# Search for row numbers on VectorE instead of an indirect scatter and gather, in a GNN kernel

**Profile.** One profiled execution on the slowest core, in us unless ns is written; L12 is line 12 of the kernel. 1 busy time (PEld: TensorE's weight loads), 2 busy tenths in 40 slices (PEclk: granted clock), 3 DMA queues, 4 the chain that ended last, 5 costly groups with the idle time before them and its releaser, 6 DMA issues. The chain is left out here.

```text
span 2180.8 us, 45773 instructions
## 1 busy us (share of the span) xinstructions
PE 1838.9 (84%) x11647; PEld 1534.5 (70%) x11647; DVE 1504.1 (69%) x5481; ACT 1209.3 (55%) x2859; POOL 1585.8 (73%) x1586
## 2 busy tenths in 40 slices
PE   1999999999999999999756666577777988888884
PEld 1899999999998988989644444455555766666663
DVE  2477777777777777777757676799993666556663
ACT  0556556565565565555446665577773455555554
POOL 2777777777777777777577775777766677777766
PEclk9999999999999999999989999655558999999997
DMA  3556656656656556565457777455553222222210
GB/s 114 161 186 190 205 182 197 205 178 202 197 169 212 181 181 207 173 198 194 143 153 199 198 201 195 126 145 149 146 136 102 61 61 61 62 60 61 58 33 14
DMA packets 347747, 321.22 MB, mean 147 GB/s; under 512 B 79871, under 2 KB 259970, under 8 KB 347268
## 3 DMA queue, kind: packets, MB, share of 16 engines
q1 hardware_dynamic: 293684, 244.75, 34.6%
q0 software_dynamic: 50176, 74.55, 14.4%
q10 hardware_dynamic: 3808, 1.06, 0.2%
HBM read 138.65 MB, written 186.04 MB: 149 GB/s over the span
## 5 line engine op out<-in xcount | busy, mean ns | idle before, releaser
L1049 POOL DMA_INDIRECT gs_l<-y_table,src_row x392 | 397.3, 1013 | 154.9 <-issue 91.2
L1062 PE MATMUL pt_l<-ident,gs_l 128*128 128x128 f32 x392 | 107.1, 365 | 185.2 <-DMA gs_l<-y_table,src_row 184.9
L887 POOL DMA_INDIRECT gs<-in_x_dram,src_idx x196 | 190.1, 970 | 99.3 <-issue 58.8
L1384 POOL DMA_INDIRECT gs_at<-x_table,src_row x196 | 197.0, 1005 | 77.8 <-issue 56.5
L1394 POOL DMA_INDIRECT out_dram<-fin_at,final_to x196 | 199.0, 1016 | 72.4 <-issue 57.8
L907 POOL DMA_INDIRECT src_row<-row_of_node,src_word x196 | 204.1, 1042 | 59.8 <-issue 59.8
L898 POOL DMA_INDIRECT row_of_node<-slot_row,slot_to x196 | 196.2, 1001 | 59.8 <-issue 59.5
L891 POOL DMA_INDIRECT gd<-in_x_dram,dst_idx x196 | 188.0, 959 | 59.8 <-issue 59.8
L1062 PEld LDWEIGHTS pt_l<-ident,gs_l 128*128 128x128 f32 x392 | 48.2, 170 | 257.2 <-issue 131.5
L853 DVE TENSOR_TENSOR u<-ob,cf 128x512 f32<-128x512 f32 x98 | 67.5, 689 | 181.6 <-PE ob L637 177.9
L616 PE MATMUL yb<-MG,r 128*128 128x128 f32 x1568 | 191.0, 275 | 0.0
(11 more groups left out here) (210 smaller groups left out, 5385.3 us busy)
## 6 DMA issues: line engine op xcount, KB each, us to landing
x_in<-in_x_dram SPq DMA_DIRECT2D x98, 256.0 KB
y_table<-y1s SPq DMA_DIRECT2D x98, 256.0 KB
y_table<-y2s SPq DMA_DIRECT2D x98, 256.0 KB, 3.8
x_table<-x1s SPq DMA_DIRECT2D x98, 256.0 KB, 2.1
out_dram<-fins SPq DMA_DIRECT2D x98, 256.0 KB, 3.1
skip_in_l<-skip_rows SPq DMA_DIRECT2D x196, 128.0 KB
dst_wide<-dst_list SPq DMA_DIRECT2D x49, 256.5 KB
y_table<-rows_s SPq DMA_DIRECT2D x98, 128.0 KB
```

Source lines behind the costliest of these rows:

```text
L887: nc.gpsimd.indirect_dma_start(out=gs[h][:, j, :], out_offset=None, in_=a["x"], in_offset=bass.IndirectOffsetOnAxis(ap=m.src_idx[:, col:co ...
L1049: nc.gpsimd.indirect_dma_start(out=gs[q][:, j, :], out_offset=None, in_=src_table, in_offset=bass.IndirectOffsetOnAxis(ap=m.src_row[:, col ...
L1062: last = nc.tensor.transpose(pt[q % 2][:, j * P:(j + 1) * P], gs[q][:, j, :], m.ident[:, :])
L1384: nc.gpsimd.indirect_dma_start(out=gs[q][:, j, :], out_offset=None, in_=m.x1_table, in_offset=bass.IndirectOffsetOnAxis(ap=m.src_row[:, co ...
```

**Old kernel.**

| what | value |
|---|---|
| median of 3 runs | 2168.79 us (2166.89 to 2169.53) |
| the profiled execution | 2182.53 us, its span 2180.8 us |
| busy over the span | PE 84%, PEld 70%, DVE 69%, ACT 55%, POOL 73% |
| L898 POOL, 196 scatters | 196.2 us busy, 1001 ns each, 59.8 us idle before them |
| L907 POOL, 196 gathers | 204.1 us busy, 1042 ns each, 59.8 us idle before them |
| L853 DVE, 98 sums `u<-ob,cf` | 67.5 us busy, 181.6 us idle before them, 177.9 of it for PE L637 |
| L1049 POOL, 392 gathers of the edge layers | 397.3 us busy, 1013 ns each, 154.9 us idle before them |

**Computes.**

```python
# x: 50000 x 128; src, dst: 25000 edges, dst sorted ascending
agg = jax.ops.segment_sum(h[src], dst, num_segments=N)    # three GIN layers, l = 0, 1, 2
z = (1.0 + eps) * h + agg
h = jax.nn.relu(z @ W1 + b1) @ W2 + b2
...
out = jnp.concatenate([x, h1, h2, h3], axis=-1) @ Wf + bf
x1 = layernorm(x + out)
# then edge attention over the same edges (softmax per dst node), x2 = layernorm(x1 + O)
```

**Modification.** The table `row_of_node` goes, with its setting up (iota and store in the preparation), its scatters and its gathers. In its place, the preparation stores `run_ends`, 196 rows of 128 floats: row t holds, for each of the 128 edges of tile t, its dst if that edge is the last of its run, and a number no node has otherwise. In each step of the node stage VectorE counts, for the four columns of sources of the step after next, how many tiles begin at or below the source (`count_tiles`, `pick_tiles`); GpSimd gathers the rows of `run_ends` that this names (four gathers per step, 512 B a row); VectorE matches them against the sources (`match`). This VectorE work stands between the two halves' `add_constant`. After the last match four operations make `src_row` (`find_rows`).

At the end of the node stage GpSimd gathers the first four units of edge layer 1 into buffers of their own (`early`), once the tables are stored; layer 1 starts from these. In the preparation the weight loads that the products need are issued and awaited apart from the others, and operations of TensorE and VectorE change their order. The last step's stores come ahead of the norms of the step before it. TensorE's two edge layers are written out without a loop.

```diff
+EARLY = 4
...
-    m.row_of_node = nc.dram_tensor("row_of_node", (N * WORDS, 1), I32).ap()
+    m.run_ends = nc.dram_tensor("run_ends", (TILES, P), F32).ap()
...
-    m.slot_to = sb("slot_to", [P, TILES], I32)
     m.final_to = sb("final_to", [P, TILES], I32)
-    m.slot_row = sb("slot_row", [P, TILES + WORDS - 1], I32)
-    m.src_word = sb("src_word", [P, TILES], I32)
+    m.src_f = sb("src_f", [P, TILES])
+    m.tile_first = sb("tile_first", [P, TILES])
+    m.slot_pos = sb("slot_pos", [P, P])
...
+    m.early = [sb(f"early{n}", [P, ER, P]) for n in range(EARLY)]
...
-            sp.wait_ge(owned, 1)
-            sp.dma_start(m.row_of_node.rearrange("(p n) c -> p (n c)", p=125),
-                         own.rearrange("p n c -> p (n c)")).then_inc(own_out, 16)
...
-            sp.wait_ge(att_made, 3)
+            sp.wait_ge(ends_ready, 2)
+            sp.dma_start(m.run_ends[0:HI, :], ends[:, 0, :]).then_inc(ends_out, 16)
+            sp.dma_start(m.run_ends[HI:TILES, :], ends[0:LO, 1, :]).then_inc(ends_out, 16)
...
-            sp.wait_ge(own_out, 16)
+            sp.wait_ge(ends_out, 32)
             sp.wait_ge(att_out, 16)
 
-        loads = [
-            (m.W1_0[:, :], a["W1"][0]), (W1[:, 0, :], a["W1"][1]), (W1[:, 1, :], a["W1"][2]),
+        first_loads = [
             (W2[:, :, :], a["W2"].rearrange("l k n -> k l n")),
             (Wf[:, :, :], a["Wf"].rearrange("(l k) n -> k l n", k=P)),
+            (W1[:, 0, :], a["W1"][1]), (W1[:, 1, :], a["W1"][2]),
+            (b2[:, :], a["b2"].rearrange("l k -> k l")),
+        ]
+        loads = [
+            (m.W1_0[:, :], a["W1"][0]),
             (m.Wq[:, :], a["Wq"]), (m.Wk[:, :], a["Wk"]), (m.Wv[:, :], a["Wv"]), (m.Wo[:, :], a["Wo"]),
             (m.b1[:, :], a["b1"].rearrange("l k -> k l")),
-            (b2[:, :], a["b2"].rearrange("l k -> k l")),
             (m.scale[:, :], a["eps"].rearrange("(o l) -> o l", o=1).to_broadcast([P, LAYERS])),
...
+                for dst, src in first_loads:
+                    act.dma_start(dst, src).then_inc(w_first, 16)
                 for dst, src in loads:
                     act.dma_start(dst, src).then_inc(w_in, 16)
...
-            nc.gpsimd.iota(own[:, :, :], pattern=[[1, N // 125], [0, WORDS]], base=0, channel_multiplier=N // 125
-                           ).then_inc(owned, 1)
-            nc.gpsimd.iota(m.slot_row[:, :], pattern=[[P, TILES + WORDS - 1]], base=N, channel_multiplier=1
-                           ).then_inc(iota_done, 1)
             nc.gpsimd.memset(m.ident[:, :], 0.0).then_inc(id_made, 1)
...
+            nc.gpsimd.iota(pos_i[:, :], pattern=[[1, P]], base=N, channel_multiplier=0).then_inc(iota_done, 1)
...
             pe.wait_ge(id_made, 2)
-            pe.wait_ge(w_in, 16 * W_DMAS)
+            pe.wait_ge(w_first, 16 * FIRST_DMAS)
             for l in range(LAYERS):
                 last = nc.tensor.transpose(pW[:, l, :], W2[:, l, :], m.ident[:, :])
             last.then_inc(w2_turned, 1)
-
-            pe.wait_ge(floats, 4)
-            for q in range(4):
-                nc.tensor.transpose(pT[q][:, 0:P], rows_f[:, q, 0, :], m.ident[:, :])
-                last = nc.tensor.transpose(pT[q][:, P:TILES], rows_f[0:LO, q, 1, :], m.ident[0:LO, 0:LO])
-                last.then_inc(turned, 1)
...
-
-            pe.wait_ge(cols_ready, 4)
-            nc.tensor.matmul(pT[0][:, 0:P], W2T[:, 2, :], Wf[:, 3, :], start=True, stop=True)
-            nc.tensor.matmul(pT[2][:, 0:1], W1[:, 0, :], b2[:, 0:1], start=True, stop=True)
-            nc.tensor.matmul(pT[2][:, 1:2], W1[:, 1, :], b2[:, 1:2], start=True, stop=True)
             for l in range(LAYERS):
                 last = nc.tensor.matmul(pC[:, 0:P], b2_wide[:, l, :], Wf[:, l + 1, :],
                                         start=(l == 0), stop=(l == LAYERS - 1))
             last.then_inc(products, 1)
+
+            pe.wait_ge(floats, 4)
+            for q in (3, 0, 1):
+                nc.tensor.transpose(pT[q][:, 0:P], rows_f[:, q, 0, :], m.ident[:, :])
+                last = nc.tensor.transpose(pT[q][:, P:TILES], rows_f[0:LO, q, 1, :], m.ident[0:LO, 0:LO])
+                last.then_inc(turned, 1)
+            pe.wait_ge(cols_ready, 3)
+            pe.wait_ge(ones_ready, 1)
+            nc.tensor.matmul(pT[1][:, 0:TILES], ones[:, :], cols[0:1, 0, :], start=True, stop=True
+                             ).then_inc(turned, 1)
+            nc.tensor.matmul(pT[0][:, 0:P], W2T[:, 2, :], Wf[:, 3, :], start=True, stop=True)
+            nc.tensor.matmul(pT[2][:, 0:1], W1[:, 0, :], b2[:, 0:1], start=True, stop=True)
+            nc.tensor.matmul(pT[2][:, 1:2], W1[:, 1, :], b2[:, 1:2], start=True, stop=True
+                             ).then_inc(products, 1)
...
-            dve.wait_ge(w_in, 16 * W_DMAS)
...
-            nc.vector.tensor_copy(m.bo[:, :, :], bo1[:, :].unsqueeze(1).to_broadcast([P, NR, P])
-                                  ).then_inc(consts, 1)
-            dve.wait_ge(att_clear, 1)
-            nc.vector.tensor_copy(att[0:ED, C_BIAS + (BG - 1) * H:C_BIAS + BG * H],
-                                  Wb1[:, 0:1].to_broadcast([ED, H])).then_inc(att_made, 1)
-            nc.vector.tensor_scalar(m.scale[:, :], m.scale[:, :], 1.0, None, ALU.add).then_inc(small, 1)
             dve.wait_ge(w2_turned, 1)
             nc.vector.tensor_copy(W2T[:, :, :], pW[:, :, :]).then_inc(w2T_ready, 1)
-
-            dve.wait_ge(id_made, 2)
             nc.vector.tensor_tensor(m.W0f[:, :], Wf[:, 0, :], m.ident[:, :], ALU.add).then_inc(consts, 1)
+
             dve.wait_ge(index_in, 128)
             for q in range(4):
...
-            nc.vector.tensor_scalar(m.src_word[:, :], cols[:, 3, :], float(WORDS), None, ALU.mult
-                                    ).then_inc(idx_done, 1)
...
-            nc.vector.scalar_tensor_tensor(out=m.slot_to[:, :], in0=eq[:, 1, :], scalar=float(SKIP),
-                                           in1=cols[:, 0, :], op0=ALU.mult, op1=ALU.add).then_inc(idx_done, 1)
+            dve.wait_ge(floats, 4)
+            nc.vector.tensor_tensor(goes_on[:, 0, :], rows_f[:, 0, 0, :], rows_f[:, 2, 0, :], ALU.is_equal
+                                    ).then_inc(goes_on_ready, 1)
+            nc.vector.tensor_tensor(goes_on[0:LO, 1, :], rows_f[0:LO, 0, 1, :], rows_f[0:LO, 2, 1, :], ALU.is_equal
+                                    ).then_inc(goes_on_ready, 1)
+            dve.wait_ge(goes_on_ready, 2)
+            nc.vector.scalar_tensor_tensor(out=ends[:, 0, :], in0=goes_on[:, 0, :], scalar=float(SKIP),
+                                           in1=rows_f[:, 0, 0, :], op0=ALU.mult, op1=ALU.add
+                                           ).then_inc(ends_ready, 1)
+            nc.vector.scalar_tensor_tensor(out=ends[0:LO, 1, :], in0=goes_on[0:LO, 1, :], scalar=float(SKIP),
+                                           in1=rows_f[0:LO, 0, 1, :], op0=ALU.mult, op1=ALU.add
+                                           ).then_inc(ends_ready, 1)
             dve.wait_ge(products, 2)
             nc.vector.tensor_copy(m.MG1[:, :], pG[:, 0:2 * P]).then_inc(prod_out, 1)
             nc.vector.tensor_copy(m.MG2[:, :], pG[:, 2 * P:4 * P]).then_inc(prod_out, 1)
+            for n, (q, dst) in enumerate(((3, m.src_f[:, :]), (0, cols[:, 0, :]), (1, cols[:, 1, :]))):
+                dve.wait_ge(turned, n + 1)
+                nc.vector.tensor_copy(dst, pT[q][:, 0:TILES]).then_inc(cols_ready, 1)
+
+            dve.wait_ge(picks, 3)
+            dve.wait_ge(att_clear, 1)
+            by_head = att[0:BP, C_SEL:C_SEL + BG * P].rearrange("p (k h d) -> p h k d", k=BG, h=H)
+            nc.vector.tensor_reduce(out=att[0:BP, C_HEAD:C_HEAD + H], in_=by_head[:, :, :, 0],
+                                    axis=mybir.AxisListType.X, op=ALU.add).then_inc(att_made, 1)
...
+            dve.wait_ge(cols_ready, 3)
+            nc.vector.tensor_tensor(eq[:, :], cols[:, 0, :], cols[:, 1, :], ALU.is_equal).then_inc(eq_ready, 1)
+            nc.vector.tensor_copy(m.src_idx[:, :], m.src_f[:, :]).then_inc(idx_done, 1)
+            nc.vector.tensor_scalar(m.dst_idx[:, :], cols[:, 0, :], float(N - 1), None, ALU.min
+                                    ).then_inc(idx_done, 1)
+            dve.wait_ge(iota_done, 1)
+            nc.vector.tensor_copy(m.slot_pos[:, :], pos_i[:, :]).then_inc(consts, 1)
+            dve.wait_ge(eq_ready, 1)
+            nc.vector.scalar_tensor_tensor(out=m.final_to[:, :], in0=eq[:, :], scalar=float(SKIP),
+                                           in1=cols[:, 0, :], op0=ALU.mult, op1=ALU.add).then_inc(idx_done, 1)
+            dve.wait_ge(turned, 4)
+            nc.vector.tensor_copy(m.tile_first[:, :], pT[1][:, 0:TILES]).then_inc(consts, 1)
+            nc.vector.tensor_copy(m.bo[:, :, :], bo1[:, :].unsqueeze(1).to_broadcast([P, NR, P])
...
-
-            dve.wait_ge(picks, 3)
-            by_head = att[0:BP, C_SEL:C_SEL + BG * P].rearrange("p (k h d) -> p h k d", k=BG, h=H)
```

(182 more changed lines are left out.)

**Effect.** Change in run time: -1.6%.

The changed kernel takes 2135.27 us (median of 4 runs, 2134.6 to 2136.57) against 2169.16 us before (4 runs, 2166.89 to 2178.45): ratio 0.9837, 95% interval 0.9808 to 0.9866, 33.9 us less. The profiled execution took 2134.81 us, its span 2133.1 us.

The account below looks back on a forecast made before the run. It took TensorE and GpSimd to bind the node stage together and GpSimd alone edge layer 1. Savings of 16 + 7 + 9 = 32 us, less 4 us for VectorE, gave 2141 us, between 2122 and 2172 us.

Parts of the forecast that it names:

- 16 us from the preparation: Preparation: without the 3.2 MB table store the indices come some 18 us sooner, less about 2 us: -16 us.
- 7 from the node stage: Node stage: GpSimd falls from sixteen to twelve transfers per step and drops out, TensorE's 1009 us stay: -7 us.
- 9 from the boundary to layer 1: Start of layer 1: eight of its gathers, 1.32 us each, move behind the last norms: -9 us net.
- 4 for VectorE: Node stage: allowance of 4 us for VectorE's new operations, expected to cost nothing or a few us.
- the 2 us that the new store of run ends was to take back: Preparation: the small new store of run ends costs about 2 us of the some 18 us gained.
- the 31 us in which TensorE was idle: Node stage: gap between 1040 us and TensorE's busy 1009 us, only some of it to be had: -7 us.
- VectorE, 2.8 to 3.5 us of new work in a wait of 3.36 us: Node stage: eight new operations at 0.30 to 0.40 us, with the pick 2.8 to 3.5 us, about fill VectorE's wait.
- The strongest way to the other side: Node stage: operations of 0.55 us overrun VectorE's wait by 1.5 us in 49 steps: 2218 us; slower had 0.14.

**Why the prediction was right, and where its terms were off.**

The forecast was 2141 us, 28 us less, summed as 16 us from the preparation, 7 from the node stage and 9 from the boundary to layer 1, less 4 for VectorE. Measured were 2135.27 us, 33.9 us less. The store that holds up the preparation and the new work that fits into VectorE's wait were seen rightly, but the terms were mis-sized in both directions, and that their sum came so close is in part luck. Stage by stage, the profile of the changed kernel (2134.81 us) against a second profile of the kernel before (2166.75 us) gives 29.8 us less in the preparation, 0.1 us more in the node stage, 3.4 us less in its tail and layer 1, 2.9 us more in layer 2 and 1.7 us less in the attention.

- **Main cause: the 3.2 MB store ahead of the index loads is gone.** With that store and the making of its numbers alone put back into the changed kernel it took 2159.45 us, 24.2 us more of the 33.9, and the node stage's first gather came at 47.36 instead of 23.60 us. The prediction named this mechanism but put the preparation at 16 us; it measured 30 us (first gather at 53.56 before, 23.60 after). Two parts of the term were wrong. The indices came 24.1 us sooner, not 18 (VectorE converts them at 37.51 us before, 13.43 after). And the 2 us that the new store of run ends was to take back did not show: from this conversion to the first gather it is 10.2 us instead of 16.1. The preparation ends with the store of the attention's constants in both kernels, 6.3 and 6.1 us from its issue to the first gather. In VectorE's new order these constants are ready sooner, so that store is issued 4.0 instead of 9.7 us after the conversion. For this reordering the prediction had no term. With the weight loads in the old order behind one wait the first gather came 3.5 us later, and the kernel took 2139.48 us.
- **Why the store cost so much**: not by its bytes alone. Stored in two transfers of 112 and 13 rows instead of one of 125, it let the first gather come at 34.66 us, and the kernel took 2144.8 us. The DMA share (how much of the time the 16 DMA engines were busy) over the store rose from 0.36 to 0.73. The Trainium skill, "DMA: Bandwidth & Descriptors", section "Why a DMA increments its semaphore by 16 and not by 1", states that a transfer is spread over the largest number of engines up to 16 that divides the outer dimension of both its sides. By that rule 125 rows go to 5 engines, 112 to 16 and 13 to 13 (an estimate from the page). The traces agree: behind the single transfer the share stood at 0.31 from 26 to 32 us, which is 5 of 16, and with the two it was 0.99 from 8 to 15 us.
- **Node stage, 7 us expected from GpSimd's relief.** The prediction had TensorE and GpSimd bind this stage together, and took part of the 31 us in which TensorE was idle, of a window of 1040, as to be had. That step failed. The window runs past the stage, and 22.8 of the 31 us lie behind its last sum (TensorE busy 1.22 us from 1076 to 1100 us). GpSimd's time was full, but with GpSimd brought back to sixteen issues per step the changed kernel took 2136.05 us at steps of 20.55 us, no slower: TensorE's order alone set the step. The second profile of the kernel before has a node stage as short as the changed one (1014.22 and 1014.29 us). In its first profile (2182.53 us) GpSimd did cost something: the 4-byte gathers took 1042 instead of 1008 ns, TensorE's edge transpositions waited 4.3 us for x rows that GpSimd gathers, the steps of the second half took 20.87 us (24 steps in 500.9 us) instead of 20.54, and the stage 8.2 us more. So as far as two profiles show, this term lies between 0 and 8 us from one execution to the next. It is likely a part of the spread of before, whose timed runs lay from 2166.75 to 2180.39 us, against 2134.6 to 2136.57 us for the changed kernel.
- **Boundary, 9 us expected.** Without the early gathers the kernel took 2140.36 us, 5.1 us more. Eight gathers saved their 10 us of issue, but layer 1's first own gather came 3.1 us later after the last sum than without them, and the term is about 5 us (6.0 from the last sum to layer 2's first gather, in one profile each). Against the kernel before, that same stretch shrank by 3.4 us in its second profile (282.42 to 279.02) and by 10.5 us in its first, so what the rest of the change did there stays open.
- **VectorE, 2.8 to 3.5 us of new work in a wait of 3.36 us.** Right, at the lower end: 2.83 us, 0.60 us of the wait left, steps of 20.54 us, so the 4 us allowed were not used. The place is what makes it free. With the same work behind the second half's constant the kernel took 2289.98 us, 154.7 us more, since TensorE then waited some 2.25 us in each step for VectorE's first scan (47.2 us in 21 waits) and ran at a lower granted clock for some 5 us after it (0.59 and 0.72 of full speed in two stretches of 2.5 us). The strongest way to the other side, operations of 0.55 us that overrun the wait, did not come about: a match took 0.27 us and a count 0.34 us from start to start. The Trainium skill, "VectorE: DVE Perf Modes", section "Two Vector instructions with no wait between them", states that an operation that writes out its accumulator is two instructions; the trace agrees, with an accumulator read of 0.08 us behind each.

What stays open: layer 2 takes 277.43 us after and 274.50 to 274.94 before, in the two profiles (275.3 to 277.2 in five variants of the changed kernel), which no run isolates (TensorE's loop written out is one candidate); and which engine ends the node stage 2.8 us later with the early gathers, though GpSimd is the only one that has more work there.

**What to carry to other kernels.**

A large store issued ahead of small loads can hold up everything behind it, and with a row count such as 125 it did so here while the DMA engines were busy only 0.31 to 0.36 of the time. Look at the share and at stretched issue times before the cost is put down to bytes. An engine whose time is full is not yet the one that binds: add work to it and see whether the step grows. A window that runs past the end of a stage shows idle time that is not to be had in it. New work on VectorE was free only in the wait where it fits; the same 2.8 us a few operations later cost 3.4 us a step here.

**What was not expected of the hardware.**

- One transfer of 125 rows kept the DMA share at 0.36 and moved 132 GB/s in its stretch; the same bytes as 112 and 13 rows 0.73 and 220 GB/s. Index loads of 34 to 64 KB behind it took up to 7.69 us to issue on the queue, against 0.32 us for the last of them with no store ahead.
- After a stall of 2.26 us in an otherwise busy TensorE the granted clock fell to 0.59 and 0.72 in the next two stretches of 2.5 us, between its two levels of 1.2 and 2.4 GHz, and the same work took 4.77 instead of 3.11 us.
- The same indirect gathers take 1042 ns each in one execution of the kernel before and 1008 ns in another; where GpSimd's issues fill the step, the node stage was 8.2 us longer in the first of the two. What slowed the issues is open.
